# A pre-norm attention and expert block: x and the staged weights share memory with key stacks 2 and 3, whose loads move between the stores of the projections

**Profile.** How to read it: one execution, slowest core, us unless ns; L and a number is a source line. 1 busy time by engine, 2 the same in 40 slices (tenths; PEclk the granted TensorE clock), 3 DMA queues, 4 the chain that set the end, 5 groups by cost and what they waited for, 6 DMA issues and landing times.

```text
span 198.6 us, 3503 instructions; the slowest of 8 cores (191.8 to 198.6 us)
## 1 busy us (share of the span) xinstructions
PE 160.3 (81%) x1320; PEld 99.2 (50%) x1320; DVE 129.9 (65%) x320; ACT 74.3 (37%) x137; POOL 48.8 (25%) x105
## 2 busy tenths in 40 slices
PE   0469569998930599999993299999999999999584
PEld 0259457886810356555541053555455555555432
DVE  4587998899940258888994164988998310040781
ACT  2164611555210011121363052566565865673110
POOL 3446920558200000000031011222322442222200
PEclk9999958999995569999999555999999999999955
DMA  6888813225899989520298329997000000000002
GB/s 125 277 257 220 238 44 119 81 97 182 198 145 199 169 151 332 100 32 2 53 158 144 78 64 172 156 237 285 7 0 3 2 3 5 0 3 0 0 2 106
DMA packets 13049, 22.08 MB, mean 111 GB/s; under 512 B 2080, under 2 KB 8736, under 8 KB 12392
## 3 DMA queue, kind: packets, MB, share of 16 engines
q1 hardware_dynamic: 13032, 21.86, 47.9%
HBM read 15.79 MB, written 5.24 MB: 106 GB/s over the span
## 4 chain that ended last, share of the span: by engine, by line
PE 56%; DMA 18%; DVE 16%; issue 3%; ACT 2%; SPq 2%; POOL 1%; DVEq 0%; ACTq 0%
DMA qs<-q_terms 14%; PE banks L913 12%; PE banks L1016 12%; PE banks L966 11%; PE banks L1001 8%; PE banks L1024 4%; PE banks L970 4%; DMA x_in<-in_x 4%; DVE xh L670 3%; DVE split L767 2%; DVE split L763 2%; DVE ln_stat L645 2%; DVE rest L758 2%; PE banks L924 1%; PE banks L879 1%
## 5 line engine op out<-in xcount | busy, mean ns | idle before, releaser
L710 DVE CUSTOM_DVE_ANT_0 junk<-banks,strip 128x512 bf16<-128x512 f32 x64 | 43.0, 688 | 24.0 <-PE banks L913 23.4
L611 ACT ACTIVATE pt<-banks 128x512 f32<-128x512 f32 (+3 forms) x72 | 41.8, 597 | 30.0 <-PE banks L1001 29.5
L503 POOL TENSOR_SCALAR_AFFINE_SELECT pt<-pt 32x128 f32<-32x128 f32 x64 | 19.6, 308 | 105.6 <-ACT pt L611 105.2
L1016 PE MATMUL banks<-pt,vg 128*32 128x128 f32 (+7 forms) x576 | 31.9, 297 | 0.7 <-ACT oT L579 0.6
L913 PE MATMUL banks<-ks_first,qs 96*128 96x512 bf16 x48 | 19.6, 412 | 10.9 <-DMA qs<-q_terms 10.7
L913 PE MATMUL banks<-ks_last,qs 96*128 96x512 bf16 x48 | 20.3, 424 | 6.9 <-DMA qs<-q_terms 6.8
L713 DVE TENSOR_REDUCE mx<-banks 128x1 f32<-128x512 f32 x32 | 22.1, 689 | 5.1 <-PE banks L913 4.7
L570 ACT ACTIVATE vg<-banks 128x512 f32<-128x512 f32 x8 | 4.8, 601 | 38.2 <-PE banks L966 38.2
L879 PE MATMUL banks<-ident,xh 128*128 128x128 f32 x32 | 7.0, 373 | 13.2 <-DVE xh L670 12.6
L1016 PEld LDWEIGHTS banks<-pt,vg 128*32 128x32 f32 x576 | 11.8, 111 | 11.4 <-issue 6.2
L913 PEld LDWEIGHTS banks<-ks_first,qs 96*128 96x128 bf16 x48 | 4.8, 101 | 24.3 <-DMA qs<-q_terms 11.1
(11 more groups left out here) (99 smaller groups left out, 250.6 us busy)
## 6 DMA issues: line engine op xcount, KB each, us to landing
k_parts<-split SPq DMA_DIRECT2D x8, 384.0 KB, 3.5
x_in<-in_x SPq DMA_DIRECT2D x8, 256.0 KB, 7.3
ks_first<-k_parts SPq DMA_DIRECT2D x2, 768.0 KB, 14.3
qs<-q_terms SPq DMA_DIRECT2D x4, 384.0 KB, 14.2
ks_last<-k_parts SPq DMA_DIRECT2D x2, 768.0 KB, 7.8
w_stage<-in_wk SPq DMA_DIRECT2D x4, 256.0 KB, 7.5
w_stage<-in_wq SPq DMA_DIRECT2D x4, 256.0 KB, 7.6
wv_stage<-in_wv SPq DMA_DIRECT2D x1, 1024.0 KB, 10.8
```

Of the source, the lines that this page charges most:

```text
L503: pool.affine_select(out=blk, in_=blk, compare_op=ALU.is_ge, fill=0.0, base=0, pattern=[[0, HG], [1, OWN]], channel_multiplier=-1).then_in ...
L611: act.activation(dst, src, ACT.Exp, scale=Q_SCALE).then_inc(s_exp, 1)
L710: dve.tensor_tensor_reduce(junk[:, AT[x] % RING, :], ring_bank(x), strip[:, :], 1.0, LOW, ALU.add, ALU.max, dst).then_inc(s_emptied, 1)
L1016: m = pe.matmul(banks[a * SLOT:(a + 1) * SLOT, O_BANK, q0:q1], vg_flat[:, kb, c:c + SLOT], pt[:, p % PB, a, 0:q1 - q0], start=(p == FIRST_ ...
```

**Timings so far.**

| | before |
|---|---|
| device time, median of 3 runs | 200.3 us (200.2 to 200.35) |
| profiled execution, slowest core | 198.6 us span |
| spans of the 8 cores | 191.8 to 198.6 us |
| TensorE busy (matmul) | 160.3 us, 81% of the span |
| VectorE busy | 129.9 us, 65% |
| ScalarE busy | 74.3 us, 37% |
| GpSimd busy | 48.8 us, 25% |
| the chain that ended last: TensorE / DMA / VectorE | 56% / 18% / 16% |
| moved by DMA | 22.08 MB, mean 111 GB/s |

**Reference program.**

```python
x = x + attention(layernorm(x))      # x: 2 x 1024 x 512, 32 heads of 16, causal softmax, output projection
x = x + experts(layernorm(x))        # 8 low-rank experts (rank 16), top 2 of a softmax router

q, k, v = (x @ W.T + b for W, b in ...)          # each reshaped to 32 heads x 16
scores = where(causal, q @ k.T / sqrt(16), -inf)
out    = softmax(scores) @ v                     # then @ Wo.T + bo
h      = (x @ A.T) * gates;  y = (h @ Bm.T) * 8/16
```

**Modification.**

- x and the staged weights have no memory of their own any more: they lie in stacks 2 and 3. wo, xq and the other late tensors keep the memory of the early ones.
- Stack loads stand between the stores: stack 0 after the store of unit 4, stack 1 after unit 6, stack 2 after unit 8, stack 3 after unit 11. Each stack's mask rows follow its load. What is loaded (six products, term by term) stays as it was.
- The middle part of the split (`part_2`) moves from VectorE to ScalarE; so do the normalisations of x tiles 4 to 7, while tile 1 goes back to VectorE. The order of loads, transposes and small operations at the start changes with it.
- The max units begin with the first V unit instead of the second.
- The first round's max rows are loaded from ScalarE's queue; the wait on mask rows is per stack.

```diff
@@ -66,25 +67,30 @@
 TPC = CH // P
-TILES_BEFORE = {0: range(0, TPC), 2: range(TPC, TT)}
+TILES_BEFORE = {0: range(0, 3), 1: range(TPC, TPC + 2), 2: range(TPC + 2, TT)}
...
 XB = len(X_BANKS)
-LN_GROUPS = [(i, i + 1) for i in range(TPC)] + [(i, i + 2) for i in range(TPC, TT, 2)]
-ACT_NORMS = (1, TPC, TPC + 1)
-PIECES = [("k", 0), ("k", 1), ("k", 2), ("q", 0), ("q", 1), ("q", 2), ("k", 3), ("q", 3)]
+ACT_NORMS = TPC
+PIECES = [("k", 0), ("k", 1), ("k", 2), ("q", 0), ("q", 1), ("k", 3), ("q", 2), ("q", 3)]
+PLACES = (0, 1, 2, 3, 0, 3, 1, 2)
 STAGE = 4
-CUT_AFTER = {3: [("w", 4)], 4: [("wv", 0)], 5: [("w", 5)], 6: [("wv", 1)], 7: [("w", 6), ("w", 7)], 8: [("wv", 2)], 9: [("wv", 3)]}
+CUT_AFTER = {3: [("w", 4)], 4: [("w", 5)], 5: [("w", 6)], 6: [("wv", 0)], 7: [("w", 7)], 8: [("wv", 1)], 9: [("wv", 2)], 10: [("wv", 3)]}
+def place_before(n):
+    return PLACES.index(PLACES[n])
 def inverted(i):
-    if i >= TT:
-        return len(LN_GROUPS) + i - TT + 1
-    return next(n for n, (m0, m1) in enumerate(LN_GROUPS) if m0 <= i < m1) + 1
+    return i + 1
@@ -139,7 +145,7 @@
-FIRST_UNITS, ROOMS = NSPLIT + 1, (5, 5, 5, 5, 5, 6, 6)
+FIRST_UNITS, ROOMS = NSPLIT, (4, 5, 5, 5, 5, 5, 5, 3)
@@ -191,6 +197,7 @@
 AT = {x: k for k, x in enumerate(RING_ITEMS)}
+MAX_ROWS_UNIT = max(u for u in range(NPROJ) if ("max rows", 0) in AFTER_PROJ[u])
...
@@ -249,8 +256,11 @@
...
         qs = sb("qs", [P, NT, HT, NQ], BF16)
-        ks_first = sb("ks_first", [P, NT // 2, HT, L], BF16)
+        stacks = [sb(f"ks{t}", [P, HT, L], BF16) for t in range(NT)]
+        x_in = stacks[2][:, :, :].rearrange("p j l -> p (j l)").bitcast(F32).rearrange("p (i d) -> p i d", i=TT)
+        staged = stacks[3][:, :, :].rearrange("p j l -> p (j l)").bitcast(F32).rearrange("p (i d) -> p i d", d=D)
+        w_stage, wv_stage = staged[:, 0:STAGE, :], staged[:, STAGE:STAGE + KC, :]
...
@@ -267,16 +277,13 @@
                 return early.enter_context(nc.sbuf_tensor(name, shape, dt))
-            x_in = sb_early("x_in", [P, TT, D])
...
             xT_hi, xT_lo = sb_early("xT_hi", [P, KC, L], F32R), sb_early("xT_lo", [P, KC, L], F32R)
-            w_stage, wv_stage = sb_early("w_stage", [P, STAGE, D]), sb_early("wv_stage", [P, KC, D])
...
             kpos_row, kpos_all = sb_early("kpos_row", [P, CH]), sb_early("kpos_all", [TT, L])
-        ks_last = sb("ks_last", [P, NT // 2, HT, L], BF16)
...
@@ -332,6 +339,13 @@
         block = ctx.enter_context(nc.Block())
+        def load_max_rows(queue, t):
+            queue.wait_ge(s_emptied, EMPTIED["max rows", t])
+            n = HT * QT
+            for m in range(MROWS):
+                queue.dma_start(qs[MAX_ROW + m:MAX_ROW + m + 1, t, :, :].rearrange("p j l -> p (j l)"),
+                                mt[m * n:(m + 1) * n, :]).then_inc(s_mrow, 16)
...
@@ -341,18 +355,20 @@
                 if n >= STAGE:
-                    sp.wait_ge(s_whi, n - STAGE + 1)
-                    sp.wait_ge(s_wlo, n - STAGE + 1)
-                sp.dma_start(w_stage[:, n % STAGE, :], (wk if kind == "k" else wq)[t]).then_inc(s_w[n % STAGE], 16)
-            for i in range(TPC):
-                load_x(i)
+                    sp.wait_ge(s_whi, place_before(n) + 1)
+                    sp.wait_ge(s_wlo, place_before(n) + 1)
+                sp.dma_start(w_stage[:, PLACES[n], :], (wk if kind == "k" else wq)[t]).then_inc(s_w[PLACES[n]], 16)
+            load_x(0)
+            load_x(1)
+            load_x(2)
             load_weight(0)
-            load_x(TPC)
-            load_x(TPC + 1)
+            load_x(3)
+            load_x(4)
+            load_x(5)
             load_weight(1)
-            load_x(TPC + 2)
-            load_x(TPC + 3)
+            load_x(6)
+            load_x(7)
...
@@ -365,8 +381,10 @@
             sp.dma_start(rb_row[:, :], rb.to_broadcast([P, E])).then_inc(s_small, 16)
-            def mask_rows_k(t, signal):
-                sp.dma_start(ks(t)[MASK_ROW:ROWS], k_rows[:, :].unsqueeze(1).to_broadcast([TT + MROWS, HT, L])).then_inc(signal, 16)
+            def mask_rows(t):
+                sp.dma_start(ks(t)[MASK_ROW:ROWS], k_rows[:, :].unsqueeze(1).to_broadcast([TT + MROWS, HT, L])).then_inc(s_rows[t], 16)
+                sp.dma_start(qs[MASK_ROW:MAX_ROW, t, :, :],
+                             q_rows[:, :].unsqueeze(1).to_broadcast([TT, HT, NQ])).then_inc(s_rows[t], 16)
@@ -399,41 +417,43 @@
                 sp.dma_start(qs[0:TERMS, t, :, :], src).then_inc(s_stack[t], 16)
-            def load_max_rows(t):
-                sp.wait_ge(s_emptied, EMPTIED["max rows", t])
-                n = HT * QT
-                for m in range(MROWS):
-                    sp.dma_start(qs[MAX_ROW + m:MAX_ROW + m + 1, t, :, :].rearrange("p j l -> p (j l)"),
-                                 mt[m * n:(m + 1) * n, :]).then_inc(s_mrow, 16)
-            for n in range(STAGE, len(PIECES)):
+            for n in range(STAGE, 6):
                 load_weight(n)
-            for u in range(8):
+            for u in range(2):
+                store_parts(u)
+            for n in range(6, len(PIECES)):
+                load_weight(n)
+            for u in range(2, 5):
...
             load_stack(0)
+            store_parts(5)
+            store_parts(6)
+            sp.wait_ge(s_pool, POOL_CONSTS - 2)
+            sp.wait_ge(s_masks, 2)
+            mask_rows(0)
             load_stack(1)
-            for u in range(8, NSPLIT):
+            mask_rows(1)
+            store_parts(7)
+            store_parts(8)
+            sp.wait_ge(s_xh, ACT_NORMS)
+            sp.wait_ge(s_xh_late, TT - ACT_NORMS)
+            load_stack(2)
+            mask_rows(2)
+            for u in range(9, NSPLIT):
                 store_parts(u)
-            sp.wait_ge(s_pool, POOL_CONSTS - 1)
-            sp.wait_ge(s_masks, 2)
-            for t in range(NT):
-                if t < NT // 2:
-                    mask_rows_k(t, s_rows)
-                sp.dma_start(qs[MASK_ROW:MAX_ROW, t, :, :],
-                             q_rows[:, :].unsqueeze(1).to_broadcast([TT, HT, NQ])).then_inc(s_rows, 16)
-            load_max_rows(0)
+            sp.wait_ge(s_whi, len(PIECES))
+            sp.wait_ge(s_wlo, len(PIECES))
+            sp.wait_ge(s_vhi, KC)
+            sp.wait_ge(s_vlo, KC)
+            load_stack(3)
+            mask_rows(3)
...
                 sp.wait_ge(s_parts[u % SB], stored_upto(u))
-            sp.nop(nofuse=True)
-            for t in range(NT // 2, NT):
-                load_stack(t)
-                mask_rows_k(t, s_rows_late)
-                if t == NT // 2:
-                    load_max_rows(1)
+            load_max_rows(sp, 1)
...
@@ -484,14 +504,18 @@
                                    op=ALU.subtract).then_inc(s_vlo, 1)
-            for m0, m1 in LN_GROUPS:
-                if m0 == TPC:
-                    weight_low(0)
-                    weight_low(1)
-                inverse_deviation(m0, m1)
+            for i in range(TPC):
+                inverse_deviation(i, i + 1)
+            weight_low(0)
+            inverse_deviation(4, 5)
+            inverse_deviation(5, 6)
+            weight_low(1)
+            inverse_deviation(6, 7)
+            inverse_deviation(7, 8)
...
             weight_low(3)
-            pool.memset(vg[:, :, :, :], 1.0).then_inc(s_pool, 1)
+            pool.memset(vg[:, :, 0:H, HD], 1.0).then_inc(s_pool, 1)
+            pool.memset(vg[:, :, H, :], 1.0).then_inc(s_pool, 1)
...
@@ -522,11 +544,12 @@
             def weight_high(n):
-                act.wait_ge(s_w[n % STAGE], 16 * (n // STAGE + 1))
+                at = PLACES[n]
+                act.wait_ge(s_w[at], 16 * (n // STAGE + 1))
                 if n >= STAGE:
-                    act.wait_ge(s_proj, last_use(PIECES[n - STAGE]) + 1)
-                act.activation(w_hi[:, n % STAGE, :], w_stage[:, n % STAGE, :], ACT.Copy).then_inc(s_whi, 1)
+                    act.wait_ge(s_proj, last_use(PIECES[place_before(n)]) + 1)
+                act.activation(w_hi[:, at, :], w_stage[:, at, :], ACT.Copy).then_inc(s_whi, 1)
...
@@ -545,22 +568,36 @@
                                bias=bias_qk[:, "qk".index(kind), t:t + 1], scale=1.0).then_inc(s_q1, 1)
-            normalise_x(ACT_NORMS[0])
+            def part_2(u):
+                w = CH if PROJ[u][0] == "k" else NQ
+                act.wait_ge(s_r1, u + 1)
+                act.activation(split[:, u % SB, 1, 0:w], rest[:, u % 2, 0:w], ACT.Copy).then_inc(s_q2, 1)
+            xT_high(0)
+            xT_high(1)
             weight_high(0)
-            for i in TILES_BEFORE[0]:
-                xT_high(i)
-            for n in range(1, STAGE):
-                weight_high(n)
+            xT_high(2)
+            xT_high(3)
+            normalise_x(4)
+            weight_high(1)
+            normalise_x(5)
+            normalise_x(6)
             part_1(0)
-            for i in ACT_NORMS[1:]:
-                normalise_x(i)
+            normalise_x(7)
+            xT_high(4)
+            xT_high(5)
```

(130 more changed lines are left out.)

**Estimate beforehand.** Two waits for stacks were taken to bound the middle; the first would only move, the second would go. The sum was 200.3 - 9.7 - 1.6 = 189.0 us, range 181.0 to 197.0.

**Effect.** Slower: a run takes 4.7% more time than it did.

The changed kernel takes 209.61 us (median of 4 runs, 208.75 to 217.44, beside 200.25 us for the kernel before on the same chip). The ratio is 1.047, with a 95% interval of 1.043 to 1.052: it is slower. In some executions of either kernel some cores show a lower granted clock and the time is several per cent longer; every ratio here is taken over the others. The profiled execution has a span of 208.1 us on its slowest core (198.6 before).

The account below looks back on a forecast made before the run.

Parts of the forecast that it names:

- The first wait only moves: TensorE's wait for stack 0 (56.0 to 66.8 us) stays: unit 7's store lands at about 70 us, 3 us later.
- From there 25.5 us of VectorE, more than the remaining V units need: After unit 7's store lands, 37 max units of 0.69 us set V's end, at 96 or 97 us.
- The second wait goes, 9.7 us: After the last V unit, the wait for stack 2 vanishes: 7.0 us plus about 2.7 us of half-clock stretch.
- The half-clock stretch: The 5.3 us after stack 2 lands, at granted clock 0.50; about 2.7 us of it was to be returned.
- The start gets shorter: Before the first stack load: 5.28 us normalisation and part 2 leave VectorE; stack 0 issued at 41, not about 51 us.
- The other side: Slower case: stores wait out full queues, V starts near 82 us, 12 us lost, 202 us; chance of slower 0.09.
- the 1.6 us: Taken off besides the 9.7 us, for 1 us of gain plus about 1 us at either end.

**Why the prediction was wrong.**

The forecast was 189.0 us (181 to 197) and the kernel took 209.6 us, 4.7% more than before. **The cause is the place of the first two stack loads.** They stand in one queue with the stores of the projections, and there are only four split buffers, so ScalarE can't begin the splits of projection units 9 and 11 until the stores of units 5 and 7, each queued behind a whole stack of 1920 KB, have landed. ScalarE waits 31.8 us for such stores. With seven buffers, the order and the bytes unchanged, the waits vanish and the kernel takes 193.8 us, faster than the 199.2 of the kernel before. The same order put into the kernel before, alone, makes it 209.0 us, against 199.2. With the first two loads put back behind the stores the changed kernel takes 190.0 to 190.7 us in its three shortest executions of seven (median 194.5), against 198.4 us for the shortest of the kernel before.

Point by point:

- **"The first wait only moves": wrong, and this is the step that failed.** The forecast was that the store of unit 7 would land at 70 us, and VectorE would start on the max units 3 us later than in the kernel before. The mechanism was named (the split of unit 11 waits for a store behind two stacks, and VectorE empties no max unit before it) but mis-sized. The forecast put 14 us on each stack, the landing time of a load before, and left out that the stores and mask rows between the loads go through the same queue and that the next stack waits for a store to land. A stack with these took 17.8 and 18.7 us. Stack 0 was issued at 43.7 us instead of 41. So the store of unit 7 landed at 80.1 us, not at 70. A second wait, of 12.6 us for the store of unit 5 behind stack 0, had no place in the forecast.
- **"From there 25.5 us of VectorE, more than the remaining V units need": wrong.** The forecast let V units run ahead while the split waited. With a ring of three banks and nobody to empty it, TensorE did three max units and 12 matmuls of V (15 in all) and then stood for 10.8 us. After that the V phase took the full 30.3 us that it took before (30.2), bound by TensorE. From 80.1 us the split chain of unit 11 cost another 2.6 us. V ended at 113.2 us against a forecast 96.5: 10.1 us by the store, 2.6 by the chain, 4.0 by the length of V.
- **"The second wait goes, 9.7 us": right in kind, 6.4 us in size.** The wait for stack 2 after the last V unit did go. From the end of V to the end of the kernel took 101.3 us before and 94.9 us after, and putting the loads of stacks 2 and 3 back behind V, alone, cost 6 to 7 us (216.0 us). The half-clock stretch was counted as a gain but stayed: the max rows of the first round were issued at 105.4 us behind the load of stack 3 and took up to 9.4 us to land (1.6 to 2.1 us before), so TensorE started the round 2.3 us late and the granted clock from 113 to 121 us was 0.61.
- **"The start gets shorter": right, but little of it arrived.** The first projection matmul ran at 10.2 us instead of 13.7, and from 12 to 28 us TensorE was busy for 14.0 us instead of 11.4. The 5.28 us normalisation on VectorE did leave the chain, though it was that of x tile 7 and not of tile 4, which ScalarE normalised already. Yet stack 0 went out only 7 us earlier (43.7 against 50.7), not 10. The store of unit 0 stood in the queue behind a weight load that waits for the low part of weight 3 until 31.0 us; it landed at 38.6, and the split of unit 4 waited 5.0 us for it.
- **The other side had been named with its mechanism**: stores that wait out a full queue, V from 82 us, 202 us in all. V did run in earnest from 82.7 us on. The 202 us was too low, as it kept the whole 9.7 us for the second wait and a shorter V phase. The chance of 0.09 for slower was far too small for a case whose arithmetic hung on two queue times.

The sum itself has one more flaw: the 1.6 us that it takes off besides the 9.7 doesn't follow from the terms that it names for them (1 us of gain and about 1 us at either end). It is too small to matter here.

In sum, by spans: V ends 15.9 us later (113.2 against 97.3), and what follows is 6.4 us shorter, which gives the 9.5 us between the spans of 208.1 and 198.6.

The Trainium skill, in "DMA: Bandwidth & Descriptors", section "Queues, rings and completion order", states that the descriptors of a ring are consumed in order on each DMA engine; the 384 KB stores here agree: the two issued right behind a stack landed after 13.9 and 14.2 us, and the four ahead of every stack after 6.1 to 7.1 us. Being late is not enough to cost time: in the kernel before, two stores behind both stacks took 21.2 and 21.9 us to land, and nothing waited for their buffers.

**What to carry to other kernels.**

A store that frees a buffer is on the critical path as soon as a bulk load stands ahead of it in the same queue. For every such store, add the bytes of the queue at the measured rate, those of the stores in between too, and follow who waits for the buffer. The bytes ahead of the store alone give too little: the first stack and the store behind it are 2304 KB, 13.5 us at 175 GB/s by estimate, and took 17.7 us; with the store and the mask rows issued before it landed they are 2880 KB, which is 166 GB/s. Before moving a load forward, move the small stores that others wait for ahead of it, or give the stage enough buffers that no one waits; and when the load lands beside a tiny transfer later on, price that one too (1.7 us alone, 9.4 us beside a stack), and make sure that it is issued first: two queues that nothing orders can swap from one execution to the next.

**What the runs showed of the hardware.**

- A 4 KB transfer that lands in 1.6 to 2.1 us where no stack load stands ahead of it (kernel before) took up to 9.4 us (changed kernel) and 10.0 us (seven buffers) when issued from ScalarE's queue behind a stack load of SyncE's, and 7.4 and 9.5 us when issued from SyncE's own queue behind it. In these runs a queue of its own did not shorten it. What helped was to be issued first: with one store moved ahead of the load of stack 1, the same transfers landed after 1.9 to 4.3 us on the cores that issued them up to 4 us ahead of the load of stack 3, and after 10.9 and 11.6 us on the one core that issued them 0.4 and 1.0 us behind its start.
- The granted clock fell after short stops too, after a stretch in which TensorE had been busy: a stop of 3.9 us was followed by 5.6 us at 0.50, that is at 1.2 of 2.4 GHz, so the stop cost more than its length. In that execution the four cores with such a stop (1.9 to 3.9 us) took 190.1 to 192.0 us, and the four without (at most 0.4 us) 183.8 to 185.0 us.
